# Dividing the softmax probabilities on GpSimd ahead of their transpose, in a fused vision transformer layer

## The chip, the cores and the metric

One Trainium2 chip, one core of it. The program has five engines that run their own queues in order and meet on semaphores: TensorE (PE), VectorE (DVE), ScalarE (ACT), GpSimd (POOL) and SyncE (SP), which here only issues DMAs. The metric is the time of one execution on the device in microseconds, median over runs.

## The reference

The input is 64 images of 3x112x112. Each is cut into 49 patches of 768 numbers, which a matrix of 768x256 turns into tokens. Attention with 16 heads of 16 numbers, causal, and a mixture of eight experts with its own small attention follow, each on a layer norm and each added to its input.

```python
h = tok(x, W, b)                                   # 64 images x 49 tokens x 256
h = h + attn(layernorm(h), w_qkv, w_proj, b_proj)
h = h + ffn(layernorm(h), Wr, Wqkv, Wo)
# in attn, per image and head:
attn = einsum('bqhd,bkhd->bhqk', rope(Q), rope(K)) * scale
attn = softmax(where(causal, attn, NEG_INF))
out = einsum('bhqk,bkhd->bqhd', attn, V).reshape(B, S, dim) @ w_proj + b_proj
```

The change touches only where the division of this softmax is made.

## The kernel before

`build_attention` handles two images at a time, a pair: 98 tokens, one image in partitions 0 to 48 and one in 64 to 112. There are 32 pairs, and a loop over t from 0 to 36 (`LAST`) is a software pipeline, written out by hand on every engine in its own order. The order of the text under `@block.tensor`, `@block.scalar`, `@block.vector` and `@block.gpsimd` is the order of each engine's queue, and every `wait` stops what stands behind it there. In step t

- TensorE (L522 to L567) makes the scores of pair t (`score`), turns the exponentials of pair t-1 so that keys are in the partitions (`transpose_probs`, eight 128x128 blocks, two halves of four), projects pair t-2 (`project`), makes the queries or keys of the next group of four pairs (t mod 4 is 0 or 1, `queries_keys`) or the values of two pairs of it (t mod 4 is 2 or 3, `values`; both only for t under 28), embeds a tile of patches where `EMBEDDED` says so (`embed`), turns a normalised tile (`first_rows`), makes router logits of pair t-4 and turns the second normalised rows of pair t-3, turns the reciprocals of pair t-1 (`inverse_sums`, L459) and last multiplies the turned exponentials of pair t-1 with the values (`attend`, L468);
- VectorE (L760 to L834) takes the row maxima of pair t (L766), subtracts them in two halves (L771), adds the projection of pair t-2 to its rows (L783) and takes their statistics, copies half of the values (L796), sums the exponentials of pair t (L801), takes the reciprocals (L810), the variance of pair t-2 (L813), the products with cosines and sines (L714, L720), the embedded tile (L686), the low parts of the normalised tile (L705), and multiplies attention's result by the turned reciprocals (L831);
- ScalarE (L630 to L672) copies the turned exponentials of pair t-1 out of their two banks (L637), makes the exponentials of pair t in two halves (L646), the high part of the next patches (L577), two of the four key blocks of a group at t mod 4 = 1 (`block_of_head`, L599), half of the values (L594), and copies small results;
- GpSimd (L895 to L920) normalises a tile (L866, L870), spreads the 16 reciprocals of a row over 256 columns (`row_wide`, L902), makes one key block at t mod 4 = 2 and 3 (`head_blocks`, L847), the low part of the next patches (L841), the power and the scaling of the second normalisation of pair t-2 (L913, L916), and at t mod 4 = 0 and 1 the sum of the rotated keys or queries (`add_turned`, L862).

The division thus comes late: the exponentials are turned and multiplied with the values as they are, and only the result is scaled, by reciprocals that took their own way over GpSimd, TensorE and ScalarE. The waits are `wait(pe, act_exp, ...)` ahead of each half of `transpose_probs` and `wait(dve, act_inv, ...)` ahead of L831. Steps 2, 3, 7, 15, 19 and all from 22 on embed nothing. `borrowed` tiles (7 and 9, in steps 0 and 1) are embedded in a bank of the projection, ahead of the queries and keys.

## Time and profile before

| | us |
|---|---|
| median of 3 runs | 429.74 |
| lowest, highest | 427.86, 430.13 |
| profiled execution | 429.36 |
| span of its instructions | 427.5 |
| TensorE busy in the span | 390.8 (91%) |
| VectorE | 314.4 (74%) |
| GpSimd | 261.2 (61%) |
| ScalarE | 204.9 (48%) |

The span runs from the first to the last instruction of the profiled execution; 1.9 us of its time lie around it. A busy time counts an engine as busy while at least one of its instructions runs; matmuls overlap in the array, so their durations add up to more than the time they take. The loop over pairs runs from about 42 to 299 us. Before it lie the first tiles and weights, behind it the routing, the experts and the scatter of their results.

### The profile page before, as it was taken

The page shows a single profiled execution, that of the slowest core. Times are in us where ns is not written, and L with a number is a line of the kernel's source. Part 1 is how long each engine was busy: PE and PEld are TensorE (multiplying, and loading weights), DVE is VectorE, ACT ScalarE, POOL GpSimd, SP SyncE. Part 2 cuts the span into 40 slices and gives each one's busy share as a digit, 9 for nine tenths or more (in the row PEclk, how much of TensorE's full clock was granted, in tenths as well). Part 3 has the DMA queues.
Part 4 walks back from the last instruction along what each step waited for, and adds up shares of the span by engine and source line. Part 5 has one row for each costly group of instructions (what it writes and reads, how often), then busy time and mean ns, then how long its engine had stood idle before and what let it go on. Part 6 is the DMA issues. An engine that isn't in the chain of part 4 may idle for free. (4 is left out here: it accounts for less than half of the span.)

```text
span 427.5 us, 12193 instructions
## 1 busy us (share of the span) xinstructions
PE 390.8 (91%) x4556; PEld 338.5 (79%) x4556; DVE 314.4 (74%) x729; ACT 204.9 (48%) x525; POOL 261.2 (61%) x235
## 2 busy tenths in 40 slices
PE   5968997899999999999899898997999889999896
PEld 2958896788888898798798677776988788987674
DVE  2566868888888888888888887894486576767364
ACT  3447265355454544544545444552113447665553
POOL 8797586888889888788785746645032364541000
PEclk9799999999999999999999999999799999999999
DMA  8751330021022112111000000000300312200044
GB/s 224 267 147 49 95 104 9 21 78 53 5 84 60 55 51 65 39 50 51 15 14 9 4 2 2 3 3 2 100 0 2 98 38 78 71 15 1 2 150 152
DMA packets 13779, 24.20 MB, mean 57 GB/s; under 512 B 1483, under 2 KB 9355, under 8 KB 13723
## 3 DMA queue, kind: packets, MB, share of 16 engines
q1 hardware_dynamic: 13723, 23.43, 18.1%
q8 instruction: 38, 0.62, 0.6%
q14 instruction: 18, 0.15, 0.1%
HBM read 17.00 MB, written 3.21 MB: 47 GB/s over the span
## 5 line engine op out<-in xcount | busy, mean ns | idle before, releaser
L637 ACT COPY probsT<-p_pT 128x392 f32<-128x392 f32 x64 | 28.0, 489 | 72.2 <-PE p_pT L385 72.2
L841 POOL TENSOR_TENSOR patch_lo<-patches,patch_hi 128x768 fp32r<-128x768 f32 x19 | 36.0, 1899 | 14.9 <-ACT patch_hi L577 14.9
L913 POOL TENSOR_TENSOR small<-small 98x1 f32<-98x1 f32 x32 | 18.1, 564 | 41.4 <-DVE small L813 41.4
L916 POOL TENSOR_SCALAR xn_all<-h_all,small 98x256 f32<-98x256 f32 x32 | 39.3, 1227 | 3.3
L766 DVE TENSOR_REDUCE row_max<-p_s 128x16 f32<-128x784 f32 x32 | 31.1, 972 | 12.8 <-PE p_s L365 12.8
L385 PE MATMUL p_pT<-consts,probs 128*128 128x128 f32 x256 | 34.9, 279 | 3.0 <-issue 3.0
L385 PEld LDWEIGHTS p_pT<-consts,probs 128*128 128x128 f32 x256 | 27.4, 141 | 12.5 <-issue 12.4
L646 ACT ACTIVATE probs<-scores 128x392 f32<-128x392 f32 x64 | 30.9, 532 | 9.4 <-DVE scores L771 9.4
L870 POOL TENSOR_SCALAR xn<-h_tile,small 128x256 f32<-128x256 f32 x26 | 32.4, 1246 | 2.7
L771 DVE TENSOR_TENSOR scores<-p_s,row_max 128x392 f32<-128x392 f32 x64 | 33.2, 561 | 1.1
L394 PE MATMUL p_mix<-w_proj,attnT 128*98 128x256 f32 x128 | 33.0, 380 | 0.5 <-DVE attnT L831 0.5
L847 POOL TENSOR_SCALAR k_blocks<-k_turned,consts 128x784 f32<-128x784 f32 x14 | 31.7, 2264 | 0.0
L801 DVE TENSOR_REDUCE row_sum<-probs 128x16 f32<-128x784 f32 x32 | 30.7, 960 | 0.4
L365 PE MATMUL p_s<-k_blocks,q_turned 32*49 32x196 f32 x1024 | 29.0, 334 | 0.0
L585 ACT CAST xnT_hi<-p_pT 128x196 fp32r<-128x196 f32 (+3 forms) x55 | 11.2, 261 | 36.6 <-PE p_pT L436 36.2
L1420 POOL TENSOR_TENSOR qk<-straight,turned 64x768 f32<-64x768 f32 x8 | 14.5, 1812 | 17.4 <-issue 11.2
L454 PE MATMUL p_s<-w_tok_hi,patch_hi 128*128 128x256 f32 x138 | 21.7, 293 | 3.4 <-ACT w_tok_hi L606 3.4
L1378 DVE TENSOR_TENSOR turned<-p_qke,slot_angles 32x768 f32<-32x768 f32 x16 | 15.2, 948 | 11.4 <-PE p_qke L1208 11.1
L454 PEld LDWEIGHTS p_s<-w_tok_hi,patch_hi 128*128 128x128 f32 x138 | 19.7, 197 | 4.4 <-ACT w_tok_hi L606 3.6
L394 PEld LDWEIGHTS p_mix<-w_proj,attnT 128*98 128x98 f32 x128 | 19.3, 165 | 4.1 <-DVE attnT L831 0.9
L796 DVE COPY v_blocks<-p_s 49x128 f32<-49x128 f32 x56 | 16.2, 289 | 8.1 <-PE p_s L426 6.7
L365 PEld LDWEIGHTS p_s<-k_blocks,q_turned 32*49 32x49 f32 x1024 | 17.2, 118 | 5.2 <-issue 5.1
(205 smaller groups left out, 1113.9 us busy)
## 6 DMA issues: line engine op xcount, KB each, us to landing
patches<-in_patchesT SPq DMA_DIRECT2D x22, 384.0 KB, 3.7
out_rows<-final SPq DMA_DIRECT2D x8, 392.0 KB
w_e<-in_L_ffn_Wqkv SPq DMA_DIRECT2D x8, 384.0 KB, 3.3
k_blocks<-in_patchesT SPq DMA_DIRECT2D x4, 384.0 KB, 8.6
h_all<-h_tile SPq DMA_DIRECT2D x13, 98.0 KB
wo_e<-in_L_ffn_Wo SPq DMA_DIRECT2D x8, 128.0 KB, 2.6
k_blocks<-in_L_tok_W SPq DMA_DIRECT2D x2, 384.0 KB, 5.6
k_blocks<-in_L_attn_w_qkv SPq DMA_DIRECT2D x1, 768.0 KB, 11.1
```

What stands on the lines that cost most here:

```text
L365: last = nc.tensor.matmul(p_s[b * TP:b * TP + T, s * 512:s * 512 + SC], q_turned[g % 2][32 * s:32 * (s + 1), half * GT + img * T:half * GT ...
L385: last = nc.tensor.transpose(dst[:, g * P:(g + 1) * P], probs[t % 2][:, hp * P:(hp + 1) * P], ident)
L394: nc.tensor.matmul(p_mix[0:TOK, 0:D], attnT[:, c * TOK:(c + 1) * TOK], w_proj[:, c * D:(c + 1) * D], start=c == 0, stop=False)
L454: last = nc.tensor.matmul(embed_bank(u), x[:, c * P:(c + 1) * P], w[:, c * D:(c + 1) * D], start=n == 0 and c == 0, stop=n == 2 and c == K ...
L646: nc.scalar.activation(view(probs[t % 2], 0, P, half * HPAIRS * TP, [[TP, HPAIRS], [1, T]]), view(scores, 0, P, half * HPAIRS * T, [[T, HP ...
L766: nc.vector.tensor_reduce(row_max[:], view(p_s, 0, P, 0, [[512, STRIPS], [T, SH], [1, T]]), AX, ALU.max).then_inc(dve_max, 1)
L771: nc.vector.tensor_tensor(view(scores, 0, P, half * 2 * SC, [[SC, 2], [T, SH], [1, T]]), view(p_s, 0, P, half * 1024, [[512, 2], [T, SH], ...
L801: nc.vector.tensor_reduce(row_sum[:], view(probs[t % 2], 0, P, 0, [[TP, HEADS], [1, T]]), AX, ALU.add).then_inc(dve_sum, 1)
L841: nc.gpsimd.tensor_tensor(patch_parts[u % 2][1][:], raw_patches(u), patch_parts[u % 2][0][:].bitcast(F32), ALU.subtract).then_inc(pool_plo, 1)
L847: nc.gpsimd.tensor_scalar(view(k_blocks[g % 2], 0, P, j * T, [[GI * SC, 2], [SC, GI], [1, T]]), view(k_turned, 0, P, 0, [[GT, 2], [T, GI], ...
L870: nc.gpsimd.tensor_scalar(xn[u % 2][:], h_tile[u % 3][:], moments[u % 2][:, 0:1], rstd[u % 2][:, 0:1], ALU.subtract, ALU.mult).then_inc(po ...
L916: nc.gpsimd.tensor_scalar(xn2_all[0:TOK, u * D:(u + 1) * D], h_all[0:TOK, u * D:(u + 1) * D], moments2[0:TOK, 0:1], rstd2[0:TOK, 0:1], ALU ...
```

## The change

GpSimd divides the exponentials of pair t-1, in place and in two halves, as the first thing of its step t, and `transpose_probs` on TensorE waits for that and no longer for ScalarE alone. It now stands behind `project` and still ahead of queries, keys and values. Spreading, turning and copying the reciprocals go, and `attend`'s result is already divided: ScalarE copies it out (`act_attn`). ScalarE interleaves its exponentials and copies by halves, and makes the third and fourth key block too, which GpSimd made before. In ten steps (t mod 4 under 2, with an embedding, from 4 on) VectorE makes the scaling of the second normalisation instead of GpSimd, at its step's end. The diff, without the declarations of buffers and semaphores:

```diff
--- before.py
+++ after.py
@@ -146,6 +146,17 @@
 
+def vector_scales(u):
+
+    t = u + 2
+    return t // GP + 1 < GROUPS and t % GP < 2 and t in EMBEDDED
+
+
+def scaled_by_vector(n):
+
+    return sum(vector_scales(u) for u in range(n))
+
+
 def last_tile(row):
@@ -348,8 +357,7 @@
                 wait(pe, pool_turn, 2 * (g + 1))
-                wait(pe, act_kb, 2 * (g + 1) + 1)
-                wait(pe, pool_kb, 2 * g)
+                wait(pe, act_kb, SH * (g + 1) - 1)
                 wait(pe, dve_sub, 2 * t)
@@ -379,7 +387,7 @@
                 for half, dst in enumerate((p_t0, p_t1)):
-                    wait(pe, act_exp, 2 * t + half + 1)
+                    wait(pe, pool_div, 2 * t + half + 1)
                     for g in range(HPAIRS // 2):
@@ -387,7 +395,7 @@
             def project(t):
-                wait(pe, dve_attn, t + 1)
+                wait(pe, act_attn, t + 1)
                 wait(pe, dve_res, t)
@@ -456,21 +464,12 @@
 
-            def inverse_sums(t):
-                wait(pe, pool_wide, t + 1)
-                wait(pe, dve_res, t)
-                wait(pe, dve_h, BORROWED[-1] + 1)
-                for c in range(DC):
-                    last = nc.tensor.transpose(p_mix[:, D + c * P:D + (c + 1) * P],
-                                               row_wide[:, c * P:(c + 1) * P], ident)
-                last.then_inc(pe_inv, 1)
-
             def attend(t):
...
                 wait(pe, dve_h, FILL_TILES + 2)
-                wait(pe, dve_attn, t)
+                wait(pe, act_attn, t)
                 for half in range(2):
@@ -491,7 +490,8 @@
             def second_rows(t):
-                wait(pe, pool_xn2, t + 1)
+                wait(pe, pool_xn2, t + 1 - scaled_by_vector(t + 1))
+                wait(pe, dve_xn2, scaled_by_vector(t + 1))
                 wait(pe, act_pT, 2 * upto(t + 3) - 1)
@@ -527,14 +527,14 @@
                     score(t)
-                if exists(t - 1, PAIRS):
-                    transpose_probs(t - 1)
                 if exists(t - 2, PAIRS):
...
                     project(t - 2)
+                if exists(t - 1, PAIRS):
+                    transpose_probs(t - 1)
                 if t == 0:
@@ -561,7 +561,6 @@
                 if exists(t - 1, PAIRS):
-                    inverse_sums(t - 1)
                     attend(t - 1)
@@ -629,23 +628,21 @@
                 g, i = t // GP + 1, t % GP
-                if exists(t - 1, PAIRS):
-                    u = t - 1
-                    wait(act, pe_av, u)
-                    for half, src in enumerate((p_t0, p_t1)):
-                        wait(act, pe_pT, 2 * u + half + 1)
-                        nc.scalar.copy(view(probsT, 0, P, half * 4 * TOK, [[TOK, 4], [T, IMGS], [1, T]]),
-                                       view(src, 0, P, 0, [[P, 4], [TP, IMGS], [1, T]])).then_inc(act_pT, 1)
                 if t == 0:
                     normal_high(6)
-                if exists(t, PAIRS):
-                    wait(act, dve_sum, t - 1)
-                    wait(act, pe_pT, 2 * (t - 1))
-                    for half in range(2):
+                for half, src in enumerate((p_t0, p_t1)):
+                    if exists(t, PAIRS):
+                        wait(act, dve_sum, t - 1)
+                        wait(act, pe_pT, 2 * (t - 1))
                         wait(act, dve_sub, 2 * t + half + 1)
...
                                              ACT.Exp, scale=float(HD) ** -0.5).then_inc(act_exp, 1)
+                    if exists(t - 1, PAIRS):
+                        wait(act, pe_av, t - 1)
+                        wait(act, pe_pT, 2 * (t - 1) + half + 1)
+                        nc.scalar.copy(view(probsT, 0, P, half * 4 * TOK, [[TOK, 4], [T, IMGS], [1, T]]),
+                                       view(src, 0, P, 0, [[P, 4], [TP, IMGS], [1, T]])).then_inc(act_pT, 1)
                 for u in EMBEDDED.get(t, ()):
@@ -656,6 +653,7 @@
                     spread_values(g * GP + (i - 2) * 2, 0)
+                    block_of_head(g, i)
                 for u in TURNED.get(t, ()):
@@ -666,10 +664,9 @@
                 if exists(t - 1, PAIRS):
-                    wait(act, pe_inv, t)
-                    wait(act, dve_attn, t - 1)
-                    nc.scalar.copy(view(row_wide, 0, P, 0, [[TOK, DC], [T, IMGS], [1, T]]),
-                                   view(p_mix, 0, P, D, [[P, DC], [TP, IMGS], [1, T]])).then_inc(act_inv, 1)
+                    wait(act, pe_av, t)
+                    wait(act, pe_proj, t - 1)
+                    nc.scalar.copy(attnT[:], p_av[:, 0:DC * TOK]).then_inc(act_attn, 1)
 
@@ -802,11 +799,12 @@
                     wait(dve, dve_st2, t - 1)
-                    wait(dve, pool_xn2, t - 2)
+                    wait(dve, pool_xn2, t - 2 - scaled_by_vector(t - 2))
+                    wait(dve, dve_xn2, scaled_by_vector(t - 2))
                     nc.vector.bn_aggr(moments2[0:TOK, :], stats2[0:TOK, :]).then_inc(dve_mom2, 1)
...
                     wait(dve, dve_sum, t + 1)
-                    wait(dve, pool_wide, t)
+                    wait(dve, pool_div, 2 * t)
                     nc.vector.reciprocal(row_inv[:], row_sum[:]).then_inc(dve_rec, 1)
@@ -824,14 +822,15 @@
                     normal_low(u)
-                if exists(t - 1, PAIRS):
-                    wait(dve, act_inv, t)
-                    wait(dve, pe_av, t)
-                    wait(dve, pe_proj, t - 1)
-                    nc.vector.tensor_tensor(attnT[:], p_av[:, 0:DC * TOK], inverse, ALU.mult).then_inc(dve_attn, 1)
                 for u in new:
...
                         first_moments(u)
+                if exists(t - 2, PAIRS) and vector_scales(t - 2):
+                    u = t - 2
+                    wait(dve, pool_rstd2, u + 1)
+                    nc.vector.tensor_scalar(xn2_all[0:TOK, u * D:(u + 1) * D], h_all[0:TOK, u * D:(u + 1) * D],
+                                            moments2[0:TOK, 0:1], rstd2[0:TOK, 0:1], ALU.subtract, ALU.mult
+                                            ).then_inc(dve_xn2, 1)
 
@@ -841,13 +840,6 @@
 
-            def head_blocks(g, j):
-                wait(pool, pool_turn, 2 * g + 1)
-                wait(pool, pe_s, GP * (g - 1))
-                nc.gpsimd.tensor_scalar(view(k_blocks[g % 2], 0, P, j * T, [[GI * SC, 2], [SC, GI], [1, T]]),
-                                        view(k_turned, 0, P, 0, [[GT, 2], [T, GI], [1, T]]),
-                                        consts[:, C_HEAD + j:C_HEAD + j + 1], None, ALU.mult).then_inc(pool_kb, 1)
-
             def add_turned(g, which):
@@ -855,8 +847,7 @@
                 else:
-                    wait(pool, act_kb, 2 * g + (g > 0))
-                    wait(pool, pool_kb, 2 * (g - 1))
+                    wait(pool, act_kb, SH * g - (g > 0))
                     if g == 1:
@@ -894,16 +885,14 @@
                 g, i = t // GP + 1, t % GP
+                if exists(t - 1, PAIRS):
+                    wait(pool, dve_rec, t)
+                    for half in range(2):
+                        part = view(probs[(t - 1) % 2], 0, P, half * HPAIRS * TP, [[TP, HPAIRS], [1, T]])
+                        nc.gpsimd.tensor_tensor(part, part, view(row_inv, 0, P, half * HPAIRS, [[1, HPAIRS], [0, T]]),
+                                                ALU.mult).then_inc(pool_div, 1)
                 for u in TURNED.get(t, ()):
                     normalize(u)
-                if exists(t - 1, PAIRS):
-                    wait(pool, dve_rec, t)
-                    wait(pool, dve_attn, t - 1)
-                    nc.gpsimd.tensor_copy(view(row_wide, 0, P, 0, [[HD, HEADS], [1, HD]]),
-                                          view(row_inv, 0, P, 0, [[1, HEADS], [0, HD]])).then_inc(pool_wide, 1)
-                if exists(g, GROUPS):
-                    if i >= 2:
-                        head_blocks(g, i)
                 for u in EMBEDDED.get(t, ()):
@@ -912,10 +901,11 @@
                                             ).then_inc(pool_rstd2, 1)
-                    wait(pool, pool_rstd2, u + 1)
-                    nc.gpsimd.tensor_scalar(xn2_all[0:TOK, u * D:(u + 1) * D], h_all[0:TOK, u * D:(u + 1) * D],
-                                            moments2[0:TOK, 0:1], rstd2[0:TOK, 0:1], ALU.subtract, ALU.mult
-                                            ).then_inc(pool_xn2, 1)
+                    if not vector_scales(u):
+                        wait(pool, pool_rstd2, u + 1)
+                        nc.gpsimd.tensor_scalar(xn2_all[0:TOK, u * D:(u + 1) * D], h_all[0:TOK, u * D:(u + 1) * D],
+                                                moments2[0:TOK, 0:1], rstd2[0:TOK, 0:1], ALU.subtract, ALU.mult
+                                                ).then_inc(pool_xn2, 1)
                 if exists(g, GROUPS) and i < 2:
```

## Rows read from the trace of the kernel before

**Rows 1.** Busy time by stretches: busy us (x instructions) per engine, clock, DMA.
```profile
120.00:140.00 20.00, 19.93 (x277) 17.55 (x262) 16.98 (x42) 11.37 (x30) 17.88 (x19) 1.00 0.21 59
...
240.00:260.00 20.00, 16.81 (x288) 14.12 (x289) 15.73 (x35) 7.68 (x23) 12.45 (x14) 1.00 0.01 2
```

**Rows 2.** Timeline of TensorE, step 10: start, busy us, engine, line, operation, names, count.
```profile
128.21 0.34 PE L359 MATMUL p_s<-mask_cols,mask_rows 64*128 64x196 bf16 x4
...
129.32 1.09 PE L385 MATMUL p_pT<-consts,probs 128*128 128x128 f32 x8
130.25 1.03 PE L394 MATMUL p_mix<-w_proj,attnT 128*98 128x256 f32 x4
...
131.23 0.40 PE L426 MATMUL p_s<-w_qkv_hi,xnT_hi 128*128 128x256 f32 x2
...
135.49 0.38 PE L464 MATMUL p_mix<-consts,row_wide 128*128 128x128 f32 x2
135.80 0.56 PE L479 MATMUL p_av<-probsT,v_blocks 128*32 128x49 f32 x32
136.36 0.34 PE L359 MATMUL p_s<-mask_cols,mask_rows 64*128 64x196 bf16 x4
```

**Rows 3.** Groups by line and shape: busy us, mean ns, idle before.
```profile
L847 POOL TENSOR_SCALAR k_blocks<-k_turned,consts 128x784 f32<-128x784 f32 x14 | 31.7, 2264 | 0.0
...
L862 POOL TENSOR_TENSOR k_turned<-turn_cos,turn_sin 128x784 f32<-128x784 f32 x8 | 14.9, 1857 | 3.9 <-DVE turn_sin L720 3.8
...
L1094 POOL TENSOR_TENSOR chosen_gate<-chosen,gates 98x3072 f32<-98x3072 f32 x1 | 5.5, 5464 | 14.8 <-DVE chosen L1074 14.8
```

**Rows 4.** Timeline of VectorE in step 10, then VectorE and GpSimd in step 23.
```profile
132.84 1.25 DVE L796 COPY v_blocks<-p_s 49x128 f32<-49x128 f32 x4 [0.45 <-PE p_s L426]
134.12 0.97 DVE L801 TENSOR_REDUCE row_sum<-probs 128x16 f32<-128x784 f32 x1
...
135.30 0.10 DVE L813 TENSOR_SCALAR small<-small 98x1 f32<-98x1 f32 x1
...
235.86 0.10 DVE L813 TENSOR_SCALAR small<-small 98x1 f32<-98x1 f32 x1
...
236.05 0.57 POOL L913 TENSOR_TENSOR small<-small 98x1 f32<-98x1 f32 x1 [3.96 <-DVE small L813]
236.72 1.23 POOL L916 TENSOR_SCALAR xn_all<-h_all,small 98x256 f32<-98x256 f32 x1
```

**Rows 5.** Timeline of TensorE, VectorE and GpSimd, the rotation in step 25.
```profile
253.33 0.54 PE L410 MATMUL p_s<-xnT_hi,w_qkv_hi 128*128 128x400 f32 x2
...
255.80 0.97 DVE L714 TENSOR_TENSOR turn_cos<-p_s,consts 128x784 f32<-128x784 f32 x1 [0.15 <-PE p_s L410]
256.70 0.96 DVE L720 TENSOR_TENSOR turn_sin<-p_s,consts 128x784 f32<-128x784 f32 x1
...
257.80 1.89 POOL L862 TENSOR_TENSOR q_turned<-turn_cos,turn_sin 128x784 f32<-128x784 f32 x1 [0.16 <-issue]
259.60 0.42 POOL L902 COPY row_wide<-row_inv 128x256 f32<-128x256 f32 x1
```

**Rows 6.** Timeline of ScalarE and GpSimd in step 9, the patches.
```profile
121.01 0.87 ACT L637 COPY probsT<-p_pT 128x392 f32<-128x392 f32 x2 [1.86 <-PE p_pT L385]
...
123.89 1.85 POOL L841 TENSOR_TENSOR patch_lo<-patches,patch_hi 128x768 fp32r<-128x768 f32 x1 [1.60 <-ACT patch_hi L577]
```

**Rows 7.** Timeline of GpSimd and TensorE, attention's first steps and its last matmuls.
```profile
39.91 2.11 POOL L862 TENSOR_TENSOR q_turned<-turn_cos,turn_sin 128x784 f32<-128x784 f32 x1 [0.78 <-DVE turn_sin L720]
...
53.32 0.56 POOL L866 TENSOR_TENSOR small<-small 128x1 f32<-128x1 f32 x1
...
53.59 0.96 PE L454 MATMUL p_mix<-w_tok_hi,patch_hi 128*128 128x256 f32 x6
...
55.81 0.54 PE L410 MATMUL p_s<-xnT_hi,w_qkv_hi 128*128 128x400 f32 x2
...
292.65 0.56 PE L479 MATMUL p_av<-probsT,v_blocks 128*32 128x49 f32 x32
```

More of the change, by code:

```diff
@@ L200, in build_attention @@
         b_high = scores[:, D:2 * D].bitcast(F32R)
-        row_wide = sb("row_wide", D)
-        inverse = row_wide[:, 0:DC * TOK]
         attnT = sb("attnT", DC * TOK)
@@ L242, in build_attention @@
                              "dve_cos", "dve_sin", "dve_kb"))
-        dve_max, dve_sub, dve_sum, dve_rec, dve_attn, dve_res, dve_st2, dve_mom2, dve_eps2, dve_v = (
-            sem(n) for n in ("dve_v", "dve_max", "dve_sub", "dve_sum", "dve_rec", "dve_attn", "dve_res", "dve_st2",
-                             "dve_mom2", "dve_eps2"))
-        pool_plo, pool_rstd, pool_xn, pool_turn, pool_kb, pool_wide, pool_rstd2, pool_xn2 = (
-            sem(n) for n in ("pool_plo", "pool_rstd", "pool_xn", "pool_turn", "pool_kb", "pool_wide", "pool_rstd2",
+        dve_max, dve_sub, dve_sum, dve_rec, dve_xn2, dve_res, dve_st2, dve_mom2, dve_eps2, dve_v = (
+            sem(n) for n in ("dve_max", "dve_sub", "dve_sum", "dve_rec", "dve_xn2", "dve_res", "dve_st2",
+                             "dve_mom2", "dve_eps2", "dve_v"))
+        pool_plo, pool_rstd, pool_xn, pool_turn, pool_div, pool_rstd2, pool_xn2 = (
+            sem(n) for n in ("pool_plo", "pool_rstd", "pool_xn", "pool_turn", "pool_div", "pool_rstd2",
                              "pool_xn2"))
```

8 lines of the change are left out of this document (4 added, 4 removed).

## The prediction

> **What bounds the kernel now.** I read the busy time by stretches first. Between 120 and 140 us TensorE is busy for 19.93 of 20 us at full granted clock, GpSimd for 17.88, VectorE for 16.98; between 240 and 260, where no patches are embedded any more, TensorE still has 16.81 [rows 1]. Then the timeline of TensorE over one whole step. Step 10 begins with its mask matmuls at 128.21 and step 11 at 136.36: 8.15 us without a gap [rows 2]. So in full steps TensorE's own work is the bound, and everything that VectorE, ScalarE and GpSimd do for the softmax lies beside it. The reason is in the order: of pair t only the scores, the exponentials and the sums are made in step t, its probabilities are turned undivided in step t+1, and the reciprocals are needed only near that step's end, where they are turned too (135.49). GpSimd may be a whole step late with them.
>
> **What goes.** TensorE loses the two turns of the reciprocals: from 135.49 to 135.80, 0.31 us a step [rows 2], 32 times, 9.9 us. This is the whole gain where TensorE is the bound. VectorE loses the multiplication by the turned reciprocals and gains ten scalings of 98x256. ScalarE swaps one copy of 128x196 for another of that size and gets 14 key blocks; GpSimd loses these, 14 x 2.26 = 31.7 us [rows 3], and the wide copy of the reciprocals, 0.42 us a step [rows 5]. Neither ScalarE nor VectorE is near a bound by this, so I cost these moves at nothing; what covers them is the loop below, which is longer than either engine's work.
>
> **What comes: two divisions a step on GpSimd, each 128x392, two inputs.** No row shows that size. The additions of 128x784 take 1.85 us, or 2.36 ns an element; the multiplication of 98x3072 by a broadcast operand takes 5.46, or 1.78 ns an element [rows 3]. By elements alone a half is 0.70 to 0.93 us. A line through both rows (1.58 ns an element) has a fixed part of 0.62 us and gives 1.24 us. I take 0.95, next to the addition, which is the nearest in size and gives 0.93, with a little for the fixed part; a pair is then 1.9 us, with ends of 1.4 and 2.5. In total 61 us come and 44 us of the above and 12 of the moved scalings go, so GpSimd's sum hardly changes. Its sum isn't what matters.
>
> The Trainium skill (GPSIMD Engine Reference, 3.1) puts such a two-input operation at about 2.6 cycles an element at 1.2 GHz, which would be an estimate of 0.85 us a half; the sum below would then be about 6 us shorter. Its section 4.1 assigns elementwise arithmetic to VectorE, as GpSimd takes about twice as long: the trace agrees, since VectorE makes 784 elements in 0.97 us and GpSimd in 1.84 [rows 5].
>
> **Where it lies.** TensorE now waits in transpose_probs for the divisions, and transpose_probs still stands ahead of the queries, keys and values in TensorE's queue. Queued behind the wait are exactly the matmuls for which VectorE waits *before* it sums the next pair. That closes a loop from pair to pair in which nothing overlaps. Call D(t) the end of the second division of pair t. Durations are from start to start, so that what overlaps in the pipelines isn't counted twice.
>
> Steps with values (t mod 4 is 2 or 3), from D(t-1) to D(t):
> (a) TensorE wakes and turns the last four blocks. Eight take 0.93 (129.32 to 130.25, where the projection began), so four take 0.47; 0.20 for the wake and the exposed weight load is my estimate (0 to 0.3). 0.67.
> (b) From the start of the values (131.23) to VectorE's copy of them (132.84) [rows 2, 4]: 1.61.
> (c) Copies, then the sum of the exponentials (134.12): 1.28.
> (d) Sum, reciprocal and the second variance, to 135.40: 1.28; GpSimd's power begins 0.09 after such an end (235.96 to 236.05): 1.37 [rows 4].
> (e) Power and scaling of the second normalisation, which stand on GpSimd behind the wait for that variance and ahead of the next divisions: 236.05 to 237.95, 1.90 [rows 4].
> (f) The pair of divisions: 1.90.
> Sum 8.73 us, against 8.15 now.
>
> Steps with queries or keys (t mod 4 is 0 or 1): (a) 0.67; (g) matmuls to the cosines, 253.33 to 255.80, 2.47; (h) cosines and sines to GpSimd's addition at 257.80, 2.00; (k) the addition to 259.60, 1.80 [rows 5]; (f) 1.90. Sum 8.84 us. Whether such a step also embeds a tile changes nothing in either sum: that work stands behind the values, queries and keys and lies beside the loop.
>
> One more thing enters some of these. ScalarE now makes exponential, copy, exponential, copy, and only then the high part of the next patches; two copies take 0.87 us, and in step 9 GpSimd's low part already waited 1.60 us for it [rows 6]. By my estimate from these rows the high part now ends some 3.1 us after D where the step before rotated and embedded too (VectorE's first subtraction ends about 0.4 after D, then 1.9 for two exponentials and two copies, then 0.8); the low part (1.85) [rows 6] and the power (0.67) [rows 4] follow, and the addition starts at 5.6 where (a), (g) and (h) alone would let it start at 5.1: by 0.5 us in the five steps 5, 9, 13, 17 and 21, by 0.2 in about four steps with t mod 4 = 0. 3.3 us in all.
>
> **The sum in the profile's own times.** The first division can start where GpSimd is free in step 1, at 53.32 [rows 7]: D(0) = 53.3 + 1.9 = 55.2. Step 1 also holds a borrowed embedding ahead of the queries, 53.59 to 55.81, 2.22 [rows 7]: D(1) = 55.2 + 2.22 + 8.84 = 66.3. Then 14 steps with values and 12 with queries or keys: D(27) = 66.3 + 122.2 + 106.1 + 3.3 = 297.9. In steps 28 to 31 there are no values; the way back goes over ScalarE alone: half 0 is divided 0.95 before D, four turns 0.67, latency 0.1, copy 0.45, second exponential 0.5, so the sum starts at D + 0.8; then (d) 1.37, (e) 1.90, (f) 1.90: 6.0 us a step. D(31) = 321.9. Turns 0.67 and copy 0.6 put the last attention matmuls at 323.2; they start at 292.65 now [rows 7]. All behind them (projection, second normalisation, routing, experts, scatter) depends only on that and shifts with it: + 30.5 us. The profiled execution took 429.36 us (span 427.5), the median of the runs is 429.74, 0.1% apart, so no correction between them: 429.4 + 30.5 = **460 us**, 7% slower. TensorE is to be idle for 1 to 3 us in each step before the turns.
>
> Nearly all of it hangs on D's loop, which is passed 32 times. Each 0.1 us in a half's duration is 6.4 us in the time: 0.70 gives 444, 1.24 gives 479. Term (a) moves it by -6 to +3. A third unknown is contention: GpSimd's addition at 39.91 took 2.11 us, the one at 257.80 took 1.89 [rows 5, 7]; if each of the ten scalings that move to VectorE does as much to GpSimd, that is 2.2 us, taken as 0.
>
> **Rivals.**
> *TensorE stays the bound, the divisions are hidden:* 429.4 - 9.9 = 419.5 us, faster. It decides where the loop of a values step is at most TensorE's own 8.15 - 0.31 = 7.84 us, so where a pair of divisions takes 1.0 us or less, 1.3 ns an element. No row of a two-input operation on GpSimd is under 1.78. For it speaks only that TensorE has no other gap now. 0.04.
> *Divisions at the rate of the broadcast multiplication,* 0.70 a half: the same loop, 444 us. For it: the same operation with the same kind of operand; against: that row is long, a fixed part vanishes in it. 0.16.
> *Divisions with the full fixed part,* 1.24: 479 us. For it: the line through two rows, and the power of a single column takes 0.57 [rows 4], so a two-input instruction that does next to nothing isn't short. Against: a power isn't a product. 0.14.
> *The clock falls.* In the eleven steps under 28 that embed nothing TensorE would idle for about 3 of 8.8 us. In the trace a stretch with 16.81 of 20 busy kept the full clock [rows 1]. At the lower level terms (a) and (b) or (g) grow by about 2 us a step, over eleven steps 22 us: 482. 0.06.
>
> **How the numbers follow.** Forecast 460 with 0.60. The range takes in fast divisions and nearly the slow ones: 442 to 478. A measurement of this kernel can tell about 0.5% from no change. Faster by over 0.5%: 0.04, the hidden divisions. Within 0.5% there is only a mixture by chance, 0.02. Slower: 0.94.
>
> **What would show it.** Right: TensorE idle ahead of the turns of the probabilities in almost every step, released by GpSimd's divisions; steps of one length, 8.7 to 8.9 us, with or without an embedding; steps 28 to 31 near 6.0; stages behind attention unchanged. Wrong: no such waits (first rival); a half of the divisions off 0.95 us (then 6.4 us for each 0.1); a lower granted clock in the steps without embeddings (fourth rival); another engine, VectorE above all, as the releaser of the long waits.

## The result, and the profile after

| | before | after |
|---|---|---|
| median, us | 428.97 | 459.45 |
| lowest, highest | 427.86, 430.13 | 458.46, 460.4 |
| profiled execution, its span | 429.36, 427.5 | 459.62, 457.8 |
| TensorE busy | 390.8 (91%) | 396.3 (87%) |
| VectorE, ScalarE, GpSimd busy | 314.4, 204.9, 261.2 | 316.5, 217.6, 259.0 |

Medians are of four executions each. The ratio is 1.072 with an interval of 1.067 to 1.077: 30.5 us slower. No engine's busy time grew by more than 13 us. Four groups of the page of after, with busy time, mean of one and the idle time before them:

```profile
L393 PE MATMUL p_pT<-consts,probs 128*128 128x128 f32 x256 | 38.7, 280 | 22.3 <-POOL probs L892 20.4
L892 POOL TENSOR_TENSOR probs<-probs,row_inv 128x392 f32<-128x392 f32 x64 | 53.4, 857 | 0.0
L906 POOL TENSOR_SCALAR xn_all<-h_all,small 98x256 f32<-98x256 f32 x22 | 26.9, 1224 | 2.3
L793 DVE COPY v_blocks<-p_s 49x128 f32<-49x128 f32 x56 | 16.2, 289 | 17.7 <-PE p_s L434 16.3
```

Its waits give that of the turns once more (us in total, times, longest):

```profile
PE p_pT L393 <- POOL probs L892: 20.4, 16, 1.8
```

The turns wait 20.4 us for GpSimd's divisions, in 16 of 32 steps, and VectorE's copies of the values, which come next in the loop of the prediction, wait 16.3 us for TensorE. Busy time by stretches of after (busy us (x instructions) of TensorE, weight loads, VectorE, ScalarE, GpSimd, then clock, DMA share, GB/s), the first a stretch of full steps, the second of steps that embed nothing:

```profile
120.00:140.00 20.00, 18.55 (x244) 16.29 (x243) 16.47 (x36) 8.98 (x22) 17.61 (x17) 1.00 0.18 53
...
280.00:300.00 20.00, 15.02 (x248) 11.32 (x246) 13.53 (x32) 10.89 (x30) 8.38 (x10) 1.00 0.01 2
```

TensorE had 19.93 and 16.81 in such stretches [rows 1]. No engine is full in either: what sets the time is a chain from one to the next. Here it is in step 23, in the timeline of after (start, busy us, engine, line):

```profile
253.12 1.65 POOL L892 TENSOR_TENSOR probs<-probs,row_inv 128x392 f32<-128x392 f32 x2
254.12 1.37 PE L393 MATMUL p_pT<-consts,probs 128*128 128x128 f32 x8 [1.57 <-POOL probs L892]
255.24 0.48 PE L434 MATMUL p_s<-w_qkv_hi,xnT_hi 128*128 128x256 f32 x2
256.95 1.25 DVE L793 COPY v_blocks<-p_s 49x128 f32<-49x128 f32 x4 [2.79 <-PE p_s L434]
258.23 0.97 DVE L798 TENSOR_REDUCE row_sum<-probs 128x16 f32<-128x784 f32 x1
259.60 0.56 POOL L902 TENSOR_TENSOR small<-small 98x1 f32<-98x1 f32 x1 [2.98 <-DVE small L811]
260.26 1.23 POOL L906 TENSOR_SCALAR xn_all<-h_all,small 98x256 f32<-98x256 f32 x1
261.45 1.66 POOL L892 TENSOR_TENSOR probs<-probs,row_inv 128x392 f32<-128x392 f32 x2
...
302.44 1.66 POOL L892 TENSOR_TENSOR probs<-probs,row_inv 128x392 f32<-128x392 f32 x2
303.43 1.37 PE L393 MATMUL p_pT<-consts,probs 128*128 128x128 f32 x8 [1.00 <-POOL probs L892]
...
308.32 1.66 POOL L892 TENSOR_TENSOR probs<-probs,row_inv 128x392 f32<-128x392 f32 x2
...
323.08 0.56 PE L478 MATMUL p_av<-probsT,v_blocks 128*32 128x49 f32 x32
```

Divisions end, the turns end, the values begin, VectorE copies, sums, GpSimd normalises and divides again: 254.77 to 263.11, 8.34 us, each link released by the one before. In the last steps the same chain without values takes 5.88 us (302.44 to 308.32). Attention's last matmuls start at 323.08, against 292.65 before [rows 7]: 30.4 us later, and the span grew by 30.3, so the stages behind attention cost what they did.

D(t), the end of the second division of pair t, read from all 64 of them, against the prediction:

| intervals of D | predicted, us | measured, us |
|---|---|---|
| t = 1 | 11.06 | 11.0 |
| 14 steps with values | 122.2 | 125.7: eight of 8.3, one 8.5, four near 9.6, t = 2 of 12.4 |
| 12 steps with queries or keys | 109.4 (3.3 for patches in it) | 107.6: ten of 8.5 to 9.1, t = 4 and 24 of 10.0 |
| t = 28 to 31 | 24.0 | 23.6 |
| D(0) to D(31) | 266.7 | 267.9 |

The sum is close, but not because each term was. Three things moved it, in opposite directions. **A pair of divisions** takes 1.65 us, not 1.90: 31 times 0.25, 7.7 us less. **VectorE is held** at the end of four steps (9 is one), where its scaling waits for GpSimd's addition and divisions. Its timeline and GpSimd's, at the end of step 8 and around the end of step 9:

```profile
127.53 1.85 POOL L853 TENSOR_TENSOR k_turned<-turn_cos,turn_sin 128x784 f32<-128x784 f32 x1 [0.47 <-issue]
...
129.12 0.41 DVE L831 TENSOR_SCALAR xn_all<-h_all,small 98x256 f32<-98x256 f32 x1
129.34 1.71 POOL L892 TENSOR_TENSOR probs<-probs,row_inv 128x392 f32<-128x392 f32 x2
...
136.61 1.89 POOL L853 TENSOR_TENSOR q_turned<-turn_cos,turn_sin 128x784 f32<-128x784 f32 x1
136.88 0.43 DVE L687 BATCH_NORM_STATS2 small<-h_tile 128x6 f32<-128x256 f32 x1
...
137.89 2.38 DVE L831 TENSOR_SCALAR xn_all<-h_all,small 98x256 f32<-98x256 f32 x1
138.45 1.67 POOL L892 TENSOR_TENSOR probs<-probs,row_inv 128x392 f32<-128x392 f32 x2
...
140.19 0.96 DVE L763 TENSOR_REDUCE row_max<-p_s 128x16 f32<-128x784 f32 x1
...
141.81 0.38 PE L434 MATMUL p_s<-w_qkv_hi,xnT_hi 128*128 128x256 f32 x1 [0.98 <-DVE scores L768]
```

In step 8 the scaling meets the last 0.26 us of GpSimd's addition and takes 0.41; it ends 0.15 us after the addition, though the divisions follow that without a gap. In step 9 the same instruction meets the last 0.62 us of the addition and takes 2.38; it ends 0.15 us after the second division. Six of the ten end as in step 8 and four as in step 9; what decides between the two is not shown. In those four the next row maximum waits behind the scaling, then the subtraction, then the values, which need the scores' bank: they start 1.69 us after D instead of 0.47. Such a step is 1.3 us longer than the others, four times, 5.1 us.

**Step 2** lost 4.1 us against the plain 8.3: GpSimd's first normalisation now stands behind the divisions, and VectorE, which has its next moments to make in a buffer that this one still reads, waits at the head of its queue. The values start 3.86 us after D(1) instead of 0.47. That is 3.4 of the 4.1 us; the other 0.7 is the way from the start of the values to their copy, 2.39 us for 1.71, at the lower clock. Steps 4 and 24 lost some 1.5 us each to the clock alone (the last section has both). Step 2 in the timeline:

```profile
65.47 1.22 POOL L861 TENSOR_SCALAR xn<-h_tile,small 128x256 f32<-128x256 f32 x1
66.80 0.18 DVE L692 BATCH_NORM_AGGREGATE small<-small 128x2 f32<-128x6 f32 x1 [4.40 <-POOL xn L861]
...
68.71 0.50 PE L434 MATMUL p_s<-w_qkv_hi,xnT_hi 128*128 128x256 f32 x2 [3.14 <-DVE scores L768]
...
71.10 0.92 DVE L793 COPY v_blocks<-p_s 49x128 f32<-49x128 f32 x3 [1.18 <-PE p_s L434]
```

### The profile page after: what moved, and what is told of

Read it like the earlier page. It is cut to its first block and busy times, and to the rows that moved or that the text cites. A ratio compares the mean times of both kernels' runs of the same rounds, so it can differ in the third digit from the quotient of the medians.

```text
span 457.8 us, 12015 instructions
## 1 busy us (share of the span) xinstructions
PE 396.3 (87%) x4492; PEld 334.8 (73%) x4492; DVE 316.5 (69%) x707; ACT 217.6 (48%) x539; POOL 259.0 (57%) x243
## 5 line engine op out<-in xcount | busy, mean ns | idle before, releaser
L638 ACT ACTIVATE probs<-scores 128x392 f32<-128x392 f32 x64 | 34.6, 541 | 93.2 <-DVE scores L768 93.2
L393 PE MATMUL p_pT<-consts,probs 128*128 128x128 f32 x256 | 38.7, 280 | 22.3 <-POOL probs L892 20.4
L892 POOL TENSOR_TENSOR probs<-probs,row_inv 128x392 f32<-128x392 f32 x64 | 53.4, 857 | 0.0
L840 POOL TENSOR_TENSOR patch_lo<-patches,patch_hi 128x768 fp32r<-128x768 f32 x19 | 35.0, 1844 | 27.3 <-ACT patch_hi L576 27.3
L644 ACT COPY probsT<-p_pT 128x392 f32<-128x392 f32 x64 | 30.3, 474 | 14.7 <-PE p_pT L393 14.7
L402 PE MATMUL p_mix<-w_proj,attnT 128*98 128x256 f32 x128 | 35.4, 399 | 1.0 <-ACT attnT L669 0.9
L598 ACT ACTIVATE k_blocks<-k_turned,consts 128x784 f32<-128x784 f32 x31 | 28.7, 957 | 0.4
L793 DVE COPY v_blocks<-p_s 49x128 f32<-49x128 f32 x56 | 16.2, 289 | 17.7 <-PE p_s L434 16.3
L906 POOL TENSOR_SCALAR xn_all<-h_all,small 98x256 f32<-98x256 f32 x22 | 26.9, 1224 | 2.3
L711 DVE TENSOR_TENSOR turn_cos<-p_s,consts 128x784 f32<-128x784 f32 x16 | 15.6, 972 | 12.7 <-PE p_s L418 12.7
```

Of the source, the lines that this page charges most:

```text
L393: last = nc.tensor.transpose(dst[:, g * P:(g + 1) * P], probs[t % 2][:, hp * P:(hp + 1) * P], ident)
L402: nc.tensor.matmul(p_mix[0:TOK, 0:D], attnT[:, c * TOK:(c + 1) * TOK], w_proj[:, c * D:(c + 1) * D], start=c == 0, stop=False)
L598: nc.scalar.mul(view(k_blocks[g % 2], 0, P, j * T, [[GI * SC, 2], [SC, GI], [1, T]]), view(k_turned, 0, P, 0, [[GT, 2], [T, GI], [1, T]]), ...
L638: nc.scalar.activation(view(probs[t % 2], 0, P, half * HPAIRS * TP, [[TP, HPAIRS], [1, T]]), view(scores, 0, P, half * HPAIRS * T, [[T, HP ...
L644: nc.scalar.copy(view(probsT, 0, P, half * 4 * TOK, [[TOK, 4], [T, IMGS], [1, T]]), view(src, 0, P, 0, [[P, 4], [TP, IMGS], [1, T]])).then ...
L840: nc.gpsimd.tensor_tensor(patch_parts[u % 2][1][:], raw_patches(u), patch_parts[u % 2][0][:].bitcast(F32), ALU.subtract).then_inc(pool_plo, 1)
```

## The experiments

Edits are against the kernel after, where not said otherwise. Theory A is the loop of the prediction, through divisions and turns; its rival is that the time lies elsewhere. Each run has the kernel before beside it on the same chip (medians 428.5 to 429.8).

**1. Turn the probabilities behind the queries, keys and values,** so that nothing of the loop waits for the divisions.

```diff
                 if exists(t - 2, PAIRS):
                     project(t - 2)
-                if exists(t - 1, PAIRS):
-                    transpose_probs(t - 1)
...
                     values(g, i)
+                if exists(t - 1, PAIRS):
+                    transpose_probs(t - 1)
```

> The changed kernel with one thing moved: TensorE turns the divided probabilities behind the queries, keys and values of the step, not ahead of them. No work is added or taken. Theory A, the loop (the wait for the divisions holds the matmuls that VectorE needs before it can sum the next pair): the loop opens in the 14 steps with values, which go from 8.3-9.6 us to TensorE's own 7.8 (embedding) or about 6. In the steps with queries or keys ScalarE's second exponential now stands behind a copy of probabilities that are turned only some 4.9 us into the step, so the sum, the rotation and the next scores are late and such a step takes about 9.2. Total about 440 us, and TensorE's waits for GpSimd's divisions nearly gone. Theory B, GpSimd and VectorE have too much to do and hold each other up: their work is the same, so the time stays near 459.

**2. The same, with both exponentials ahead of both copies on ScalarE,** so that the exponentials don't wait for the late turns.

```diff
-                for half, src in enumerate((p_t0, p_t1)):
+                if exists(t, PAIRS):
+                    for half in range(2):
...
+                if exists(t - 1, PAIRS):
+                    for half, src in enumerate((p_t0, p_t1)):
```

> As e1_turn_later, and ScalarE makes both exponentials before the two copies of the turned probabilities. Theory A: with the second exponential no longer behind the turns, nothing of the loop is left and TensorE's own work is the bound: the kernel before less 0.31 us a step, 420 to 430 us. Theory B: near 459. If the ScalarE order matters only as in e1, the difference between e1 and this run is 12 steps x 0.7 us, 8 us or more.

Measured: 513.8 us, ratio 1.200 (1.191 to 1.209), and 494.9, 1.153 (1.145 to 1.161). Every expectation missed, that of A by the most. Waits of the second (us in total, times, longest), and its timeline at one end of step:

```profile
POOL patch_lo L841 <- ACT patch_hi L576: 75.0, 17, 7.2
ACT probsT L645 <- PE p_pT L393: 61.3, 32, 3.5
...
PE p_s L434 <- DVE scores L769: 22.2, 14, 4.9
```

```profile
138.74 1.84 POOL L854 TENSOR_TENSOR k_turned<-turn_cos,turn_sin 128x784 f32<-128x784 f32 x1
138.81 3.53 DVE L832 TENSOR_SCALAR xn_all<-h_all,small 98x256 f32<-98x256 f32 x1 [0.29 <-POOL small L903]
140.53 1.66 POOL L893 TENSOR_TENSOR probs<-probs,row_inv 128x392 f32<-128x392 f32 x2
...
142.26 0.96 DVE L764 TENSOR_REDUCE row_max<-p_s 128x16 f32<-128x784 f32 x1
...
143.87 0.65 PE L418 MATMUL p_s<-xnT_hi,w_qkv_hi 128*128 128x400 f32 x2 [3.47 <-DVE scores L769]
```

The turns also fill the time in which TensorE waits for VectorE to clear the scores' bank. Moved back, they leave that gap open and are late themselves; ScalarE's copies are late by them, the high parts of the patches stand behind the copies, the low parts on GpSimd wait for these (75.0 us), and GpSimd's power behind them comes so late that VectorE's scaling meets the addition and both divisions, 3.53 us. It is another and longer loop, and the clock fell more often as well (0.952 in the mean of the second, 0.978 in after), which is not taken out here. So these two runs say nothing against A, and nothing for it: they moved a step that had a second duty. How much each link of it costs was read here, not tried.

**3. Divide the first half twice** (it leaves out nothing, but the output is not the reference's): one more instruction of 0.87 us in the loop.

```diff
+                        if half == 0:
+                            nc.gpsimd.tensor_tensor(part, part, view(row_inv, 0, P, 0, [[1, HPAIRS], [0, T]]),
+                                                    ALU.mult).then_inc(pool_twice, 1)
+                            wait(pool, pool_twice, t)
```

> The changed kernel, with the first half divided twice (the output is then not the reference's), which adds one GpSimd instruction of 128x392 for each pair, 0.81 us and some 0.1 for a wait. Theory A: all of it lies in the loop, which is passed about 32 times: +26 to +30 us, 486 to 490 us. If GpSimd's divisions are half hidden, as a theory would have it by which VectorE's or TensorE's work is the bound in the steps with an embedding, only the steps without one grow: +10 us or less.

Measured: 491.15 us, 31.7 more than after. Its group, and that of the scalings:

```profile
L895 POOL TENSOR_TENSOR probs<-probs,row_inv 128x392 f32<-128x392 f32 x32 | 27.7, 867 | 0.0
L833 DVE TENSOR_SCALAR xn_all<-h_all,small 98x256 f32<-98x256 f32 x10 | 4.8, 482 | 0.0
```

Values steps went from 8.3 to 9.2 us by D, the last ones from 5.9 to 6.8: 0.9 in most of them for an instruction of 0.87 (two of the last four took 7.5 and 7.2, steps 23 and 27 took 10.1 and 10.5). GpSimd, busy for only 57% of the span of after, hands every added microsecond to the end: A holds. From D(0) to D(31) the kernel takes 295.2 us instead of 267.9, 27.3 more, for 31 x 0.87 = 26.9; that the two agree so closely is chance, since the hold on VectorE is absent here (0.48 us a scaling, some 5 us less) and the clock fell in more steps (0.937 in the mean, 0.978 in after). Of the rest 2.6 us lie ahead of D(0), 2.3 behind D(31).

**4. All scalings back to GpSimd.**

```diff
-    return t // GP + 1 < GROUPS and t % GP < 2 and t in EMBEDDED
+    return False
```

> The changed kernel, but GpSimd keeps all scalings of the second normalisation; VectorE makes none. In the changed kernel's trace four of VectorE's ten scalings take 2.3 to 2.4 us instead of 0.41, each while GpSimd's addition and divisions run, and the next pair's loop is 1.2 us longer. Theory A with this stall: the steps behind (6, 10, 14, 18) lose 1.2 us each, 5 us in all; but a scaling of 1.2 us stands in GpSimd's queue again between power and addition in ten steps, where it costs 0.75 us (t mod 4 = 0, GpSimd idle 0.47 there) to 1.2 us (t mod 4 = 1), 4 to 10 us: total 458 to 465 us. A theory by which VectorE's stall is a main part of the loss gives 450 or less.

Measured: 463.5 us, 1.082 (1.075 to 1.090), about that of after. The steps that ended 9.6 us apart are 8.3 apart again, as the hold on VectorE is gone; but the scaling is back in the loop, and seven of the steps with queries or keys went from 8.5 to 9.1 up to 9.3 to 9.8. D(0) to D(31) is 267.7, as in after. By D the move of the scalings is worth nothing as it stands; by the medians it is worth 4 us, with intervals that overlap.

**5. Divide pair t in its own step t,** behind the low part of the patches and ahead of the power, instead of at the head of step t+1.

```diff
-                if exists(t - 1, PAIRS):
-                    wait(pool, dve_rec, t)
...
+                if exists(t, PAIRS):
+                    wait(pool, dve_rec, t + 1)
```

> The changed kernel with GpSimd's order altered and nothing else: the divisions of pair t stand in GpSimd's step t, behind the low part of the patches and ahead of the second normalisation and the rotation's addition, not at the head of step t+1. Theory A (the loop): of a values step's loop (8.33 us in the trace) the power and the scaling, 1.85 us, drop out, of a rotation step's loop the products (2.0) and the addition (1.8). Both are then shorter than TensorE's own work, which is 0.31 us a step less than in the kernel before: 418 to 428 us, and if VectorE's scalings are still held by GpSimd (2.4 us in place of 0.41), up to 435. Theory B, GpSimd's amount of work: unchanged at 459.

Measured: 446.5 us, 1.041 (1.035 to 1.047): 13.0 gained, not 30. The wait of the turns for the divisions is gone from the list of waits. What came in its place, at the end of step 8 in its timeline:

```profile
126.42 1.86 POOL L853 TENSOR_TENSOR k_turned<-turn_cos,turn_sin 128x784 f32<-128x784 f32 x1
126.49 1.94 DVE L831 TENSOR_SCALAR xn_all<-h_all,small 98x256 f32<-98x256 f32 x1 [0.69 <-POOL small L902]
...
128.35 0.96 DVE L763 TENSOR_REDUCE row_max<-p_s 128x16 f32<-128x784 f32 x1
...
129.97 0.64 PE L418 MATMUL p_s<-xnT_hi,w_qkv_hi 128*128 128x400 f32 x2 [1.39 <-DVE scores L768]
```

Now nine of the ten scalings begin with an addition or just behind its start, as GpSimd's power releases both, and take 1.8 to 2.0 us; the tenth meets its end and takes 0.75.

**6. Both exponentials ahead of both copies,** turns and divisions as in after.

```diff
-                for half, src in enumerate((p_t0, p_t1)):
+                if exists(t, PAIRS):
+                    for half in range(2):
```

> The changed kernel, ScalarE making both exponentials before the two copies of the turned probabilities. Theory A: in values and rotation steps the loop does not go over the second exponential, so they stay at 8.3 and 8.5 to 9.0 us; only in steps 28 to 31 it does, and they go from 5.88 to about 5.5. Total 456 to 459 us. If the interleaving of ScalarE is a cause of the loss, clearly less: 450 or under.

Measured: 459.24 us, 1.072 (1.064 to 1.080). The interleaving is no part of the 30 us.

**7 and 8. The scaling in another form,** with two tensors as inputs, in the kernel after and in that of experiment 5.

```diff
-                    nc.vector.tensor_scalar(xn2_all[...], h_all[...], moments2[0:TOK, 0:1], rstd2[0:TOK, 0:1],
-                                            ALU.subtract, ALU.mult)
+                    nc.vector.scalar_tensor_tensor(xn2_all[...], h_all[...], moments2[0:TOK, 0:1],
+                                                   view(rstd2, 0, TOK, 0, [[0, D]]), ALU.subtract, ALU.mult)
```

> The changed kernel, VectorE's ten scalings made by an instruction that takes the reciprocal deviation as a second (broadcast) tensor and not as a scalar for each partition; same result. If the 2.3 to 2.4 us of four of them come from the form of the instruction, which waits while GpSimd's instruction runs, they take about 0.4 us now, the steps 6, 10, 14 and 18 go from 9.57 to about 8.4 us, and the kernel to about 454. If the stall comes from the data or the wait for GpSimd's power, nothing changes: 459.

> e5 and e7 together. Theory A: 418 to 424 us, TensorE busy as in the kernel before and 0.31 us a step less; faster than the kernel before by 1 to 2.5%. The difference to e5 is what VectorE's stalls cost when nothing else is late, 0 to 10 us.

Measured: 460.17 us, 1.071 (1.064 to 1.079), and 449.2, 1.047 (1.038 to 1.056); both as without the edit. The group in the seventh:

```profile
L831 DVE SCALAR_TENSOR_TENSOR xn_all<-h_all,small 98x256 f32<-98x256 f32 x10 | 13.4, 1336 | 0.0
```

1336 ns in the mean, where after has 1222: this form is held just so. The next experiment changes the place instead.

**9. Experiment 5, with VectorE's scalings one step later,** behind the second statistics, where GpSimd makes no two-input work.

```diff
+                if exists(t - 3, PAIRS) and vector_scales(t - 3):
+                    u = t - 3
...
-                if exists(t - 2, PAIRS) and vector_scales(t - 2):
-                    u = t - 2
```

> e5_divide_at_once, and VectorE's ten scalings stand one step later, behind the second statistics of the next pair, where the trace of e5 shows GpSimd idle (it waits 2.4 us there for the high part of the patches). In e5 each of these scalings takes 1.9 to 2.0 us, as it stands beside GpSimd's addition, and the next maxima, scores and queries are 1.5 us late; steps 5, 6, 9, 10, ... take 9.4 to 10.4 us. Theory A with contention: the scalings take about 0.4 us, these steps go to 8.7 and 7.9, ten steps lose 1.4 us each, 432 us. If the length of the scalings has to do with what they wait for and not with GpSimd's instruction beside them, 445.

Measured: 433.05 us over ten runs (428.3 to 438.0; 431.6 without the three longest), 1.011 (1.007 to 1.015), 13.4 less than experiment 5. Its scalings by line, against those of experiment 5:

```profile
L786 DVE TENSOR_SCALAR xn_all<-h_all,small 98x256 f32<-98x256 f32 x10 | 4.4, 445 | 0.0
```

```profile
L831 DVE TENSOR_SCALAR xn_all<-h_all,small 98x256 f32<-98x256 f32 x10 | 18.0, 1801 | 3.9 <-POOL small L902 3.9
```

13.6 us less in ten instructions, 13.4 less in the time: the hold went into the end nearly in full. The spread of the runs allows no closer reading, and by the medians without the longest it is 14.9.

**10. Experiment 9, with both exponentials and the high part of the patches ahead of the copies.** Against experiment 9:

```diff
+                    for half in range(2):
...
+                if exists(t - 1, PAIRS):
+                    wait(act, pe_av, t - 1)
+                    for half, src in enumerate((p_t0, p_t1)):
```

> e9, and ScalarE makes the two exponentials and the high part of the next patches before the copies of the turned probabilities. The low part, the divisions, the power and the rotation's addition on GpSimd then start about 0.9 us earlier. Theory A: with TensorE the bound in full steps already, 0 to 8 us less than e9: 424 to 432 us, at best 1% faster than the kernel before. If another engine's wait has taken TensorE's place, the copies being late costs something: within 2 us of e9.

Measured: 432.4 us, 1.012 (1.004 to 1.020), the same as 9 within its interval.

**11. The moves without the division:** the kernel before, with the projection ahead of the turns, exponentials and copies interleaved, and all key blocks on ScalarE. Against before:

```diff
-                if exists(t - 1, PAIRS):
-                    transpose_probs(t - 1)
                 if exists(t - 2, PAIRS):
                     project(t - 2)
+                if exists(t - 1, PAIRS):
+                    transpose_probs(t - 1)
```

> The kernel before with three of the change's moves and without its division: the projection ahead of the turns on TensorE, exponentials and copies interleaved by halves on ScalarE, and all key blocks on ScalarE (GpSimd makes none). The prediction costed these at nothing, as they lie beside TensorE's work: 428 to 431 us, no difference. If GpSimd's relief from 31.7 us of key blocks is worth something by itself, 425 or less; if ScalarE's new order or work costs, 433 or more, and that part of the loss would not be the loop's.

Measured: 431.7 us over ten runs, 1.006 (1.003 to 1.009). The moves cost 2.6 us by themselves by the ratio, 3.2 by the medians. By the starts of the scores, steps 7, 15 and 19 take 6.8 us instead of 6.05, but the steps behind them are as much shorter, and step 27 starts at 264.05 us in this kernel and at 264.06 in the one before. What is lost lies behind: steps 27 to 30 take 23.2 us instead of 20.5.

**12. Experiment 9 with before's order on TensorE and ScalarE:** turns ahead of the projection, copies ahead of the exponentials. Against experiment 9, on TensorE:

```diff
+                if exists(t - 1, PAIRS):
+                    transpose_probs(t - 1)
                 if exists(t - 2, PAIRS):
                     project(t - 2)
-                if exists(t - 1, PAIRS):
-                    transpose_probs(t - 1)
```

> e9, and the turns and copies of the probabilities stand again where the kernel before has them: TensorE turns them ahead of the projection, ScalarE makes both copies ahead of both exponentials. The divisions stay on GpSimd, made at once in the pair's own step. Theory A: in full steps TensorE's own work is the bound as in e9 (8.7 and 7.9-8.0 us). In steps 28 to 31 ScalarE's second exponential stood behind a copy in e9 (5.2 us); without that the loop over the division, turns, projection, attention and the next scores gives about 4.8. Steps 7, 11, 15 and 19 go from 6.8 to about 6.1. Total 424 to 430 us, against 433 for e9; level with the kernel before or up to 1% faster. If the early turns catch the second division unfinished in full steps, 433 or more.

Measured: 436.5 us over six runs, 1.015 (1.011 to 1.020). In its last steps the early turns meet the divisions again:

```profile
280.12 1.65 POOL L899 TENSOR_TENSOR probs<-probs,row_inv 128x392 f32<-128x392 f32 x2 [2.08 <-DVE row_inv L816]
...
281.12 1.37 PE L393 MATMUL p_pT<-consts,probs 128*128 128x128 f32 x8 [1.03 <-POOL probs L899]
```

So with the divisions the projection ahead of the turns pays for itself, or the interleaving does; the two were put back together and aren't told apart. The intervals of the two runs overlap, so it is not certain that either pays.

**Where the 30.5 us went,** from the chain of versions: 13.0 for divisions at the head of the next step (after to 5), 13.4 for scalings that GpSimd holds (5 to 9), 2.6 for the moves (11), and 1 to 2 for the rest (9 against 11, whose intervals overlap). The shares hold for this order of versions alone. In after the held scalings cost 5.1 us; with the divisions out of the way the scaling begins beside the start of the addition and not near its end, and the hold grows to 13.4. Opening the loop was thus worth some 21 us (13.0 + 13.4 - 5.1, an estimate), of which 8 were lost again at once. And the moves, which cost 2.6 us without the division, show no loss with it (experiment 12).

No version is faster than the kernel before. In experiment 9 the turns of the reciprocals are gone, 9.9 us by the prediction's row, and TensorE's busy time is 5.5 us less than before (385.3 for 390.8). In the profiled execution, the fastest of its ten, the stretch from step 3 to step 22 takes 155.8 us instead of 159.6, by the starts of the scores; steps 27 to 30 take 22.5 instead of 20.5. What holds these last steps is open.

## Why the prediction was right, and where not

- **The bound and its loss: right.** TensorE's own work gave way to a loop through GpSimd that nothing covers. Experiment 3 shows it most directly: an instruction of 0.87 us put into it made most steps 0.9 longer.
- **Loop terms.** Step 23 gives, against the prediction: (a) 0.47 for 0.67, the weight load and the wake cost nothing beyond the four turns; (b) 1.71 for 1.61; (c) 1.28 and (d) 1.37 as predicted; (e) 1.85 for 1.90; (f) 1.66 for 1.90; 8.34 for 8.73. Two readings in the working are slightly off, and nothing hangs on them: GpSimd's 1.84 us for 784 elements is 1.89 in rows 5 and 1.86 in the mean in rows 3, and the work that leaves GpSimd adds up to 45 us, not 44.
- **(f) was mis-sized.** One division takes 0.842 to 0.919 us, 0.850 in the middle, and 0.81 from start to start; I had taken 0.95. I put a fixed part on top of the addition's rate; the size of 392 needed none, as it lies near the addition's time per element by itself (0.93) and a little under it. The Trainium skill (GPSIMD Engine Reference, 3.1) led to 0.85, which this trace bears out.
- **Contention: the wrong side.** I priced what VectorE would do to GpSimd (0 to 2.2 us, taken as 0). GpSimd was hardly touched (additions of 1.89 us beside a scaling); VectorE was, by up to 2 us an instruction, in the scalings that I had costed at nothing. In after this is 5.1 us, and by experiment 9 it is the main reason why removing the divisions' wait alone (experiment 5) brought 13 us and not 30.
- **Step 2 was missed.** I named what the divisions push back on GpSimd in steps with patches, but not the normalisation of step 2, which stands behind them since they head the queue, and the VectorE wait behind that: 3.4 us of the 4.1 that step 2 lost.
- **The clock.** TensorE did idle, and in most light steps the granted clock stayed full; the fourth rival's fall in all of them didn't come. It fell in steps 2, 4 and 24, below, and cost 3.7 us there.
- **The moves: not quite nothing.** 2.6 us by experiment 11.
- **The patches' slip was about right:** steps 5, 9, 13, 17 and 21 took 8.8 to 9.1 where the light step 25 took 8.5; 0.3 to 0.6 for the 0.5 predicted.
- **Its signs.** Turns wait for GpSimd, but in 16 steps of 32, for 1.3 us in the mean, not in almost every one: where VectorE is held or TensorE full, the turns come after the divisions. Steps of one length: only by D, and only eight of 8.3; by the starts of the scores they run from 6.1 to 12.4. The last steps (5.9) and the stages behind attention held.

The forecast of 460 against 459.45 is thus a true mechanism with errors that cancelled; that it came within 1 us is luck. Between D(0) and D(31): -7.7 for the divisions and -5.2 for (a) (26 times 0.20), against +5.1 for the hold, +4.1 for step 2 (0.7 of it the clock), +3.0 for the clock in steps 4 and 24, +1.4 for (b), and 0.5 left over, in all +1.2; D(0) itself came 1.3 us earlier. With the divisions alone sized right it would have been about 452.

## What to carry to other kernels

Ask of an engine that is half idle not how much it has to do but when its result is needed: work that had a whole step of slack became a link of 1.65 us in a chain passed 32 times. Before moving an instruction, list all that it does by standing where it stands; the turns, moved to shorten one chain (experiments 1 and 2), uncovered a longer one. And where an operation goes to VectorE, see what GpSimd runs beside it at that moment, since ten instructions of 0.44 us cost some 13 us there (experiment 5) and next to nothing one step later.

## What the runs showed of the hardware

**A VectorE scaling waits for GpSimd, which waits far less for it.** The 98x256 scaling from SBUF to SBUF takes 0.40 us with GpSimd idle (98.48 in experiment 9), 1.94 beside an addition (126.49 to 128.43 in experiment 5, the addition to 128.28), 2.38 in step 9 of after (137.89 to 140.27, the divisions to 140.12), and 3.53 beside an addition and both divisions (138.81 to 142.34 in experiment 2, the divisions to 142.19). Each time it ends 0.15 us after a GpSimd instruction, but not always after the last of a row without a gap: in step 8 it ended at 129.53, 0.15 after the addition, and the first division, on record from 129.34, took 0.90 us where it mostly takes 0.85. So it can get its turn between two instructions, or wait through three. Nor does every GpSimd instruction hold it. In experiment 9 six of the ten scalings lie beside GpSimd's one-input normalisation (1.23 us): three took 0.40 in the middle of it, three took 0.53 to 0.57 and ended 0.15 after it. The statistic at 136.88, beside the addition of step 9, took its usual 0.43.

The Trainium skill (SBUF — State Buffer, two separate sides) calls the port pair that both engines share an exclusive lock, held for a whole instruction, and counts VectorE's instructions in a two-port mode and, while GpSimd reads SBUF, those with two SBUF inputs among its users. The traces agree for the additions and divisions, and experiment 7 for the second kind too (2.3 to 2.5 us in four scalings); for the three scalings of 0.40 us in the middle of a normalisation they do not, and there the measurement decides.

**The clock fell in single light stretches.** Busy time and granted clock (the column after the busy times, as a share of the full one) in steps 2, 4 and 24 of after, then the matmuls of the keys in step 24:

```profile
68.00:72.00 4.00, 3.29 (x42) 2.96 (x46) 2.69 (x8) 3.14 (x9) 0.00 (x0) 0.68 0.02 4
...
88.00:92.00 4.00, 4.00 (x25) 3.98 (x24) 1.86 (x2) 0.00 (x0) 2.09 (x2) 0.76 0.32 93
...
262.00:266.00 4.00, 3.46 (x16) 3.24 (x17) 1.89 (x6) 1.33 (x4) 1.63 (x3) 0.75 0.00 0
```

```profile
264.08 0.87 PE L418 MATMUL p_s<-xnT_hi,w_qkv_lo 128*128 128x400 f32 x2
264.74 0.87 PE L418 MATMUL p_s<-xnT_lo,w_qkv_hi 128*128 128x400 f32 x2
265.41 0.87 PE L418 MATMUL p_s<-xnT_hi,w_qkv_hi 128*128 128x400 f32 x2
```

TensorE had waited 1.68 us ahead of the turns in step 24. The matmuls then start 0.67 us apart, where they start 0.38 apart at the full level (264.02 and 264.40 in experiment 7): this is the lower of the two, 1.2 GHz, for some 3 us. D(24) came after 10.0 us; in experiments 4, 6 and 7, which have the same work in that step, after 8.5. So 1.5 us for one fall, in one of these four profiles; in step 23 of after, behind a wait of 1.57 us, none came. What decides is open.
